# Fewer value-operand instructions in the first block, and a tail with three open units and all finals on VectorE

**Trace summary.** The page is one execution under the profiler, slowest core; times in us unless marked ns, Lnnn a source line. Parts: engine busy times, 40 slices in busy tenths (PEclk is TensorE's granted clock), DMA queues, the critical chain, the costliest instruction groups (busy, mean ns, idle before and its releaser), DMA issues.

```text
span 1035.2 us, 31249 instructions; the slowest of 8 cores (1025.2 to 1035.2 us)
## 1 busy us (share of the span) xinstructions
PE 818.6 (79%) x12525; PEld 801.9 (77%) x12525; DVE 861.0 (83%) x1349; ACT 753.8 (73%) x719; POOL 506.9 (49%) x619
## 2 busy tenths in 40 slices
PE   3966577857566666666969898999989999999595
PEld 2866567757566666666959898999989999999485
DVE  6998999888679777977999999797978969796196
ACT  4887899877877787778869897987879597950011
POOL 2440000790087008700875858583838576687530
PEclk9999899988988999898989998998989999999898
DMA  8996299999999999999999999998999989960000
GB/s 289 316 342 210 75 315 343 323 323 341 345 325 335 330 345 313 344 343 328 311 340 302 342 297 317 304 342 300 304 299 287 340 283 343 304 205 3 1 18 27
DMA packets 43431, 288.58 MB, mean 279 GB/s; under 512 B 5078, under 2 KB 6166, under 8 KB 9622
## 3 DMA queue, kind: packets, MB, share of 16 engines
q1 hardware_dynamic: 43286, 286.58, 83.9%
HBM read 284.43 MB, written 2.13 MB: 277 GB/s over the span
## 4 chain that ended last, share of the span: by engine, by line
DVE 25%; DMA 23%; PE 15%; ACT 15%; issue 13%; POOL 8%; DVEq 1%; ACTq 0%; POOLq 0%; SPq 0%
DMA adjb<-adj 23%; ACT edge L555 9%; DVE cmp L789 7%; DVE m L808 5%; DVE m L802 4%; PE acc L1007 4%; PE acc L1009 4%; PE acc L1031 3%; PE acc L1033 3%; ACT cmp L547 2%; DVE h_own L808 1%; DVE h_own L802 1%; POOL t L1190 1%; PE acc L980 1%; DVE um L725 1%
## 5 line engine op out<-in xcount | busy, mean ns | idle before, releaser
L1031 PE MATMUL acc<-w,m 128*128 128x132 f16 x3520 | 462.9, 229 | 154.7 <-DVE m L808 142.3
L555 ACT ACTIVATE edge<-adjb 128x2048 uint8<-128x2048 f32 x248 | 465.7, 1907 | 63.7 <-DMA adjb<-adj 63.2
L1031 PEld LDWEIGHTS acc<-w,m 128*128 128x128 fp8e4 x3520 | 365.1, 104 | 164.3 <-issue 164.1
L1033 PE MATMUL acc<-w,m 128*128 128x132 f16 x3520 | 463.2, 232 | 0.0
L1033 PEld LDWEIGHTS acc<-w,m 128*128 128x128 fp8e4 x3520 | 356.0, 101 | 1.9 <-issue 1.8
L789 DVE TENSOR_SCALAR cmp<-f1row,nodes 128x512 uint8<-128x512 f32 (+1 forms) x512 | 348.5, 721 | 0.3 <-DVE small L821 0.2
L547 ACT ACTIVATE cmp<-f1row,nodes 128x512 uint8<-128x512 f32 (+1 forms) x256 | 197.6, 825 | 63.0 <-DVE m L808 49.0
L802 DVE SCALAR_TENSOR_TENSOR m<-cmp,edge 128x1024 uint32<-128x1024 uint32 x110 | 143.6, 1306 | 97.8 <-ACT edge L555 77.1
L1137 POOL TENSOR_TENSOR sums<-sums,low 128x528 f32<-128x528 f32 (+1 forms) x12 | 21.6, 1799 | 349.3 <-ACT low L623 348.9
L808 DVE SCALAR_TENSOR_TENSOR m<-edge,m 128x1024 uint32<-128x1024 uint32 x110 | 149.3, 1357 | 0.0
L1007 PE MATMUL acc<-w,m 128*128 128x128 f16 x1184 | 136.0, 219 | 1.1 <-DVE m L896 1.1
(11 more groups left out here) (224 smaller groups left out, 1205.7 us busy)
## 6 DMA issues: line engine op xcount, KB each, us to landing
adjb<-adj SPq DMA_DIRECT2D x248, 1024.0 KB, 13.3
w<-x SPq DMA_DIRECT2D x7, 1024.0 KB, 17.2
w<-adj SPq DMA_DIRECT2D x4, 1024.0 KB, 19.4
feat_own<-adj SPq DMA_DIRECT2D x2, 1024.0 KB, 25.9
pk<-adj SPq DMA_DIRECT2D x2, 1024.0 KB, 25.4
f1row<-f_scratch SPq DMA_DIRECT2D x4, 512.0 KB, 11.6
f1row<-f_scratch SPq DMA_DIRECT2D x8, 256.0 KB, 11.4
w<-x SPq DMA_DIRECT2D x2, 512.0 KB, 4.7
```

The source lines that it names most:

```text
L555: act.activation(edge[:, c % 2, i % 2 * (CH // 2):(i % 2 + 1) * (CH // 2)], half_of(i), ACT.Relu, scale=CLASS_SCALE).then_inc(S["edge_done ...
L1031: pe.matmul(acc[:, i, 0:2 * W], masks1[mask_slot(c)][:, cs].bitcast(F8), w1[:, j, 0, :], start=first, stop=False, skip_group_check=True)
L1033: last = pe.matmul(acc[:, i, 2 * W:4 * W], masks2[mask_slot(c)][:, cs].bitcast(F8), w1[:, j, 1, :], start=False, stop=final, skip_group_ch ...
```

**Starting point.**

| what | value |
|---|---|
| median of 3 runs | 1035.79 us |
| profiled execution | 1036.77 us, its slowest core's span 1035.2 us |
| TensorE (PE) busy | 818.6 us, 79% |
| VectorE (DVE) busy | 861.0 us, 83% |
| ScalarE (ACT) busy | 753.8 us, 73% |
| GpSimd (POOL) busy | 506.9 us, 49% |
| DMA | 288.58 MB, mean 279 GB/s |

**Task.**

```python
h = jnp.maximum(_layernorm(x, axis=-1), 0.0)
feat_1 = h @ a[:F]; feat_2 = h @ a[F:]
e = leaky_relu(feat_1 + feat_2.T, 0.2)
U = softmax(where(adj > 0, e, -9e15), axis=1);  P = 0.5 * U
prop_u = U @ h                                  # first hop
rowsum = jnp.sum(U * P, axis=1)
coe = sigmoid(temp)
xi = h * rowsum[:, None]
feat = coe[2] * (prop_u - xi) + (1 - coe[2]) * (h + prop_u - xi)
feat = sign(feat) * where(abs(feat) > 1e-6, abs(feat) - 1e-6, 0)
pu = U @ feat                                   # second hop
odd = feat - coe[3] * pu
even = pu + odd * rowsum[:, None]
odd = coe[0] * odd + (1 - coe[0]) * h0
return x + coe[1] * even + (1 - coe[1]) * odd
```

**Modification.** First block: VectorE no longer writes the two extra columns (the weight and its square) of each value tile; a new function `columns` makes them once for all tiles, high and low part, in ten small operations. The values come out of VectorE scaled by LO (2^11), ScalarE's `high` copies them with scale 1/LO, and `rest` is one operation that writes the low part straight to `w1`; ScalarE's `lower` is gone. `coefficients` moves from chunk 2 to chunk 14.

Tail: three units (r = 0, 1, 2) are open at once instead of two. All their steps with rj < 7 come first, then their three with rj = 7, then the other units. GpSimd adds rows for r = 0 to 3 ahead of the last block's features instead of 0 to 6; it then does the last first-half combine (VectorE did), and the row and mean additions of all units. VectorE does all eight finals (six before), without the mean additions.

```diff
-POOL_FINALS = 2
+OPEN = 3
-BATCHES = [(r, g) for gs in (range(CPO - 1), range(CPO - 1, CPO)) for r in range(2) for g in gs]
-BATCHES += [(r, g) for r, g in sorted(PACKS) if r >= 2]
+BATCHES = [(r, g) for r, g in sorted(PACKS) if r < OPEN and g < CPO - 1]
+BATCHES += [(r, CPO - 1) for r in range(OPEN)]
+BATCHES += [(r, g) for r, g in sorted(PACKS) if r >= OPEN]
...
+STEPS = [(k, r, rj) for k, r, rj in STEPS if r < OPEN and rj < GROUPS - 1] + \
+        [(k, r, rj) for k, r, rj in STEPS if r < OPEN and rj == GROUPS - 1] + \
+        [(k, r, rj) for k, r, rj in STEPS if r >= OPEN]
...
+            return 4 + 2 * (n % 2) if n < GROUPS else (4, 6, 0, 2)[n % 4]
...
+            return (S["comb_done"], n + 1) if n < GROUPS else (S["v_final_done"], n - GROUPS + 1)
...
 # combine, part 1 (a final)
-                then(eng.tensor_tensor(tb, f_mean[:, :].unsqueeze(1).broadcast_to([P, UT, FO]), spread(empty[:, sl], UT),
-                                       ALU.mult))
-                then(eng.tensor_tensor(row, row, tb, ALU.add))
...
+            if part == 1:
+                eng.wait_ge(S["rows_done"], r + 1)
...
 # ScalarE: high, and lower gone
-                    act.wait_ge(S["v_done"], 3 * (2 * n + s + 1))
-                    act.activation(w1[:, t0:te, s, 0:W], sums[:, n % 2, 0:te - t0, s, :], ACT.Copy).then_inc(S["hi_done"], 1)
-
-            def lower(n):
...
-                    act.activation(w1[:, t0:te, s, W:2 * W], sums[:, n % 2, 0:te - t0, s, :], ACT.Copy, scale=LO)\
-                        .then_inc(S["lo_done"], 1)
+                    act.wait_ge(S["v_done"], 2 * n + s + 1)
+                    act.activation(w1[:, t0:te, s, 0:FO], sums[:, n % 2, 0:te - t0, s, 0:FO], ACT.Copy, scale=1.0 / LO)\
+                        .then_inc(S["hi_done"], 1)
...
 # VectorE: value, rest
+                for s, qs in enumerate((q1, q1p)):
+                    dve.tensor_tensor(sums[:, n % 2, 0:te - t0, s, 0:FO], h_own[:, ts, :], spread(qs[:, ts], te - t0),
+                                      ALU.mult).then_inc(S["v_done"], 1)
...
-                    dve.tensor_tensor(v, v, w1[:, t0:te, s, 0:W], ALU.subtract).then_inc(S["res_done"], 1)
+                    dve.scalar_tensor_tensor(w1[:, t0:te, s, W:W + FO], w1[:, t0:te, s, 0:FO], -LO,
+                                             sums[:, n % 2, 0:te - t0, s, 0:FO], ALU.mult, ALU.add)\
+                        .then_inc(S["lo_done"], 1)
...
+            def columns():
+
+                dve.wait_ge(S["own_done"], NXG)
+                for s, (qs, q0, squares) in enumerate(((q1, q, pr), (q1p, qp, ppr))):
+                    dve.tensor_tensor(squares, qs, q0, ALU.mult).then_inc(S["cols_done"], 1)
+                    dve.tensor_scalar(w1[:, :, s, FO], qs, 1.0 / LO, None, ALU.mult).then_inc(S["cols_done"], 1)
+                for s, squares in enumerate((pr, ppr)):
+                    dve.wait_ge(S["cols_done"], 2 * s + 1)
+                    dve.tensor_scalar(w1[:, :, s, FO + 1], squares, 1.0 / LO, None, ALU.mult).then_inc(S["cols_done"], 1)
+                for s, (qs, squares) in enumerate(((q1, pr), (q1p, ppr))):
+                    for i, column in enumerate((qs, squares)):
+                        dve.wait_ge(S["cols_done"], 6)
+                        dve.scalar_tensor_tensor(w1[:, :, s, W + FO + i], w1[:, :, s, FO + i], -LO, column, ALU.mult,
+                                                 ALU.add).then_inc(S["cols_done"], 1)
+
             value(0)
             mask2(0)
+            columns()
             rest(0)
...
-                if c == 2:
+                if c == CPB - 2:
                     coefficients()
...
 # VectorE: the tail
+            placed = 0
             for k in range(len(BATCHES)):
-                unpack(k)
-                if k == closes[0] + 2:
+                if k == OPEN * CPO + 2:
                     dve.wait_ge(S["f_sum"], 1)
...
-                    combine(dve, GROUPS - 1, "v_comb_chain")
...
+                unpack(k)
+                while k >= UM_SLOTS and placed < GROUPS and unit_steps(placed) <= steps_to(k - UM_SLOTS):
+                    combine(dve, GROUPS + placed, "v_comb_chain")
+                    placed += 1
+            for r in range(placed, GROUPS):
+                combine(dve, GROUPS + r, "v_comb_chain")
...
 # GpSimd: rows, features and combines of the own blocks
                 if b == NB - 1:
-                    for r in range(GROUPS - 1):
+                    for r in range(GROUPS // 2):
                         add_rows(r)
                 features(b)
-                if b < NB - 1:
-                    combine(pool, b - OB, "comb_chain")
-            for r in range(POOL_FINALS):
-                combine(pool, GROUPS + r, "comb_chain")
+                combine(pool, b - OB, "comb_chain")
+            for r in range(GROUPS):
+                if r >= GROUPS // 2:
+                    add_rows(r)
+                add_mean(r)
```

More of the change, by code:

```diff
@@ L103, in steps_to, with unit_steps @@
 def steps_to(k):
-    return sum(1 for step in STEPS if step[0] <= k)
+    return max(d + 1 for d, step in enumerate(STEPS) if step[0] == k)
+def unit_steps(r):
+    return STEPS.index((BATCHES.index((r, CPO - 1)), r, GROUPS - 1)) + 1
 ALPHA, EPS, THRESH = 0.2, 1e-5, 1e-6
@@ L302, in build_program @@
         names = """const_done tr_done ht_done vdots_done f_sb a_in temp_in stats_done aggr_done ve_done seed_done rstd_chain nb_done relu_done own_done sum_done
-            dots_done f_first f1_ps f1_sb f1_out a_row_in gm_chain gm_ps sig_e coef_chain z_done exp_done q_done q2_done v_done hi_done res_done
+            dots_done f_first f1_ps f1_sb f1_out a_row_in gm_chain gm_ps sig_e coef_chain z_done exp_done q_done q2_done v_done hi_done cols_done
             lo_done h_red h_sum edge_done cmp_done act_cmp_done mask_done pack_chain pack_done mm_done half_done  sums_out
@@ L350, in unit_bank @@
         def unit_bank(n):
-            return 4 + 2 * (n % 2)
+            return 4 + 2 * (n % 2) if n < GROUPS else (4, 6, 0, 2)[n % 4]
         def hop2_parts(n):
@@ L388, in then @@
                 eng.wait_ge(S[chain], steps_of[chain])
+            eng.wait_ge(S["taken_done"], 2 * (n + 1))
+            then(eng.tensor_tensor(so, so, lo, ALU.add))
+            eng.sem_inc(S["added_done"], 1)
             if part == 0:
@@ L396, in combine @@
                 then(eng.tensor_tensor(row, row, spread(ki[:, sl], UT), ALU.mult))
-                if r == GROUPS - 1:
-                    eng.wait_ge(xh_in[1], 32)
-                    then(eng.tensor_scalar(tb, xh_of(r)[1], k0, None, ALU.mult))
-                    then(eng.tensor_tensor(row, row, tb, ALU.add))
[L401 to L406, removed]
-                then(eng.tensor_tensor(tb, f_mean[:, :].unsqueeze(1).broadcast_to([P, UT, FO]), spread(empty[:, sl], UT),
-                                       ALU.mult))
[L409 to L412, removed]
             then(eng.tensor_tensor(ta, so[:, :, 0, :], spread(pr[:, sl], UT), ALU.mult))
@@ L590, in high @@
                 for s in range(2):
-                    act.wait_ge(S["v_done"], 3 * (2 * n + s + 1))
-                    act.activation(w1[:, t0:te, s, 0:W], sums[:, n % 2, 0:te - t0, s, :], ACT.Copy).then_inc(S["hi_done"], 1)
-            def lower(n):
-                t0, te = VALUE_TILES[n]
-                for s in range(2):
-                    act.wait_ge(S["res_done"], 2 * n + s + 1)
-                    act.activation(w1[:, t0:te, s, W:2 * W], sums[:, n % 2, 0:te - t0, s, :], ACT.Copy, scale=LO)\
-                        .then_inc(S["lo_done"], 1)
+                    act.wait_ge(S["v_done"], 2 * n + s + 1)
+                    act.activation(w1[:, t0:te, s, 0:FO], sums[:, n % 2, 0:te - t0, s, 0:FO], ACT.Copy, scale=1.0 / LO)\
+                        .then_inc(S["hi_done"], 1)
             high(0)
-            lower(0)
             high(1)
@@ L629, in take_unit @@
                 else:
-                    act.wait_ge(S["step_done"], steps_to(BATCHES.index((n - GROUPS, CPO - 1))))
+                    act.wait_ge(S["step_done"], unit_steps(n - GROUPS))
                 if n < 2:
@@ L643, in _ @@
                 edge_half(2 * c)
-                if c == 2:
-                    lower(1)
                 if c == block_end(b_out) + 1:
@@ L658, in _ @@
                     take_sums(b_out, 0)
-                if 2 <= c < CPB and c % CPX == 0:
-                    lower(c // CPX + 1)
                 if 2 <= c < CPB - CPX and c % CPX == 1:
@@ L833, in _ @@
             dve.wait_ge(S["exp_done"], 2)
-            dve.tensor_scalar(q1, q, HOP1_M, None, ALU.mult).then_inc(S["q_done"], 1)
-            dve.tensor_scalar(q1p, qp, HOP1_M, None, ALU.mult).then_inc(S["q_done"], 1)
+            dve.tensor_scalar(q1, q, HOP1_M * LO, None, ALU.mult).then_inc(S["q_done"], 1)
+            dve.tensor_scalar(q1p, qp, HOP1_M * LO, None, ALU.mult).then_inc(S["q_done"], 1)
             dve.wait_ge(S["q_done"], 4)
@@ L854, in rest @@
```

(39 more changed lines are left out.)

**Forecast.** It took ScalarE with VectorE to pace the first block, and TensorE's hole, then queued finals, to limit the tail. 1035.8 - 4 (first block) - 13 (tail) = 1018.8 us, range 1012 to 1027.

**Effect.** The kernel now needs 1.3% less time.

The changed kernel takes 1024.01 us, the median of 4 runs (1019.4 to 1024.17), against 1037.07 us for the kernel before, measured beside it. The ratio is 0.9866 with a 95% interval of 0.984 to 0.9892: 13.1 us faster, where 17.0 were forecast.

A forecast was written before the change was run, and what follows sets the result against it.

The forecast's parts named there:

- The first block: From 110 to 140 us, fewer ScalarE copies and VectorE operations restart the load stream earlier: 4 us gained.
- the 5 us removed: First block: ScalarE's scaled copies taken away, 1.16 us a pair, four or so; not all comes through, 4 us taken.
- The hole ahead of the feature sum: Tail: TensorE's 11.6 us idle stretch ending at 976.20 with the feature sum; closing it was put at 11 us.
- six more steps: Tail: the third open unit puts six steps of 1.77 us, 10.6 us of TensorE work, before the feature sum.
- the hole closes from both sides: Tail: features start earlier by dropping 10.1 us of GpSimd row additions, and 10.6 us of steps precede the sum: 11 us.
- The lighter VectorE: Tail: VectorE loses a combine and, in each final, two mean operations (about 1.1 us), but does eight finals, not six.
- the combine that leaves VectorE: Tail: VectorE loses the last first-half combine, about 8 us, of which TensorE waits some 3.
- the queued finals: After TensorE's end: finals of 3.3 us each, queued, then limit, giving about 2 us more.
- VectorE and GpSimd slowing each other: Tail: a loss of 1 us, taken off 14 us to leave 13.
- The other side: Tail: GpSimd's 40 us list runs half as long again, end 16 us later; without first-block gain about 1039 us; slower 0.03.

**Why the prediction was mostly right, and where it missed.**

**What made the kernel faster.** The kernel is 13.1 us faster (ratio 0.9866). The main cause is the tail: from the end of the streamed loop to the end of the span it takes 79.3 us instead of 91.8. About half of these 12.5 us comes from closing the 11.6 us in which TensorE waited for the last block's features: with both means against the wait taken back (two open units, the rows of seven units ahead of the last features) TensorE waited 10.0 us again and the stretch took 85.7 us, 6.4 more than in the changed kernel. The other 6.1 us are the last 1.6 us of that wait and, by difference, less work on VectorE behind the feature sum. The first block adds about 4 us (alone it gave 0.9964 of the time before, 4.1 us), and about 3 us go back to a cost that the prediction had not seen. In the mean of the cores of the two traced executions the first 160 of the 256 half chunks are through 3.8 us earlier, the rest of the stream takes 3.4 us longer and the tail 12.5 less: together 12.9.

**The first block: 4 us forecast, 4.1 measured, but mostly from another place.** The argument was that from 110 to 140 us the loads wait for slots that ScalarE and VectorE free (DMA 0.44 busy, ScalarE 29.35 of 30 us), so that what leaves ScalarE there restarts the stream earlier, by less than the 5 us removed since VectorE is nearly as full. The 15th half chunk of the adjacency was through ScalarE 4.2 us earlier, what DMA moved in that window rose from 135 to 171 GB/s, and with this part alone the loop ended 3.4 us earlier. But 3.7 of the 4.2 us arise at once, between the 10th and the 11th half chunk. There the kernel before has the coefficient operations on VectorE, 2.7 us from the first of them to the next mask operation, and ScalarE stands 2.99 us waiting for a mask; with the first block alone changed that wait is 0.30 us. One pair of ScalarE's copies (1.16 us) goes at the same place. From the 11th to the 15th half chunk, where another pair goes, the lead grows by only 0.4 us. The prediction named the move of the coefficients but took the 4 us from ScalarE's 5, so that the size came out right is in part luck. No run moved the coefficients alone; this is read from the traces.

**The hole ahead of the feature sum: 11 us forecast, 11.6 closed, but not worth its length.** That GpSimd would start the last features some 10 us earlier against the loop, and TensorE have six more steps to do, both came true: the features start 1.1 us before the loop's end, not 8.1 behind it, 18 steps stand ahead of the sum and not 12 (five by the third unit, one by the new order of the steps), and of TensorE's waits behind the loop one of 0.5 us is left. The 10.0 us of wait that came back with both means taken away cost 6.4 us at the end of the span. But "the hole closes from both sides" hid that either side is enough. With the row additions moved but two units open the wait was 1.6 us and the stretch 79.7 us; with three units open but the row additions as before, 1.8 us and 80.2 us. The third unit, the more intricate of the two, is worth 0.4 us beside the other. And TensorE's gain is not the kernel's: its last matmul moved 15.6 us towards the loop's end (13.2 us fewer waits, 13.7 before and 0.5 after in the mean of the cores, and by difference 2.4, for which the lower clock behind the hole is the likely cause), but the end of the span only 12.5, because the end is now VectorE's. After TensorE is done the changed kernel needs 13.6 us, the one before 10.5. VectorE's timeline of core 0 in the changed kernel shows the queue of finals, each released by the one before it:

```profile
1004.81 0.69 DVE L396 TENSOR_TENSOR sums<-sums,low 128x512 f32<-128x512 f32 x1 [0.27 <-DVE edge L410]
...
1008.05 0.69 DVE L396 TENSOR_TENSOR sums<-sums,low 128x512 f32<-128x512 f32 x1 [0.27 <-DVE edge L410]
...
1011.28 0.69 DVE L396 TENSOR_TENSOR sums<-sums,low 128x512 f32<-128x512 f32 x1 [0.26 <-DVE edge L410]
...
1014.51 0.69 DVE L396 TENSOR_TENSOR sums<-sums,low 128x512 f32<-128x512 f32 x1 [0.27 <-DVE edge L410]
```

One final each 3.24 us, as forecast (3.3); before it was one each 4.43 us (1025.48 to 1029.91 between the same operation of the last two).

**The lighter VectorE: about 2 us net forecast beside the hole, some 4.5 to 6 measured.** The prediction named 11 us for the hole, some 3 for the combine that leaves VectorE and about 2 for the queued finals; these make 16, and it stated 14, less 1 for VectorE and GpSimd slowing each other. Nothing in it says what takes the 2 us off. Measured, the hole was over-sized and the lighter VectorE under-sized by about as much, so that the tail's total (13 forecast, 12.5 measured) came out by luck. With 10.0 us of the hole back, TensorE's end still came 3.9 us closer to the loop's end (77.4 us, 81.3 before): 1.6 us of that is the shorter hole, and the waits of 1.4 and 1.1 us behind it are gone, since VectorE unpacks at once behind the sum instead of doing a combine of 8 us first. The finals behind TensorE's end needed 8.3 us instead of 10.5. No run took this part alone.

**The step that failed: what GpSimd and VectorE do to each other.** The prediction put 1 us on it, in the tail. The cost was in the own blocks, where the prediction had nothing: the change also moves the addition of the low part to the front of each combine (the diff as shown leaves these lines out), and there GpSimd's 128x512 addition falls on the first of the operations with which VectorE packs masks, ahead of the next masks, which TensorE waits for. Of 160 first pack operations on the 8 cores 50 took over 1.2 us, 14 before (0.68 us is the undisturbed one); 30 of the 50 overlap that addition, none of the 14 does. The stream from half chunk 160 to its end took 354.0 us, not 350.6. With that addition back in its old place and all else as changed, 18 were over 1.2 us and none overlapped it, that stretch took 347.8 us, and the kernel 1019.71 us (0.9842), close to the 1018.8 forecast for the change without this cost. The size of the cost has some play. The five kernels with the early addition took 351.1 to 354.0 us for that stretch, the three without it 347.8 to 350.6; averaged over the cores and four executions each, the old place of the addition is worth 2.6 us. About 3 us is an estimate from these two. What made the other 20 long operations was not looked into. The Trainium skill, "SBUF — State Buffer", section "Who interferes with whom", says that VectorE and GpSimd share one pair of ports, that a VectorE operation with two SBUF inputs needs it against a GpSimd operation that reads SBUF, and that the first to be issued keeps it for its whole instruction. The trace agrees: on core 2 the pack with two inputs, started 0.22 us behind a 1.44 us addition, took 1.77 us, which is the 1.22 us left of the addition and most of its own 0.68.

**The other side.** GpSimd's longer list behind the last features (some 40 us) was named as the way to a slower kernel, with an end 16 us later if it ran half as long again. Half of 40 is 20, and no row gives the 16. It did not come to that: the last row was ready at 1003.14 us on core 0, and the last final, which needs it, began at 1014.51.

**What to carry to other kernels.**

When two edits aim at the same wait, price each alone: here either of them closed an 11.6 us hole to under 2 us, and the second was worth 0.4 to 0.9 us. Follow the gain to the engine that ends last, since TensorE's 15.6 us became 12.5 at the end of the span. When an engine that looks full is relieved, look at which single wait goes: here, by the traces, some 2 us of small operations ahead of a mask gave more of the first block's lead than the copies taken off ScalarE. And read a diff for order changes in helpers that run elsewhere too: a two-input operation of GpSimd moved ahead by a few microseconds costs nothing on GpSimd and about 3 us where it meets the operation of VectorE that TensorE waits for.

**What the runs showed of the hardware.**

A wait of TensorE can cost more than its length. Before, the granted clock was 0.51 of full speed from 969 to 979 us, the 1.2 GHz level, after TensorE had stood idle from 964.6 on, and the two matmuls of the feature sum took 2.04 to 2.05 us on every core; in the changed kernel, with TensorE busy up to them, they took 1.08 us, and the clock from 960 to 980 us was 1.00. Core 0 before:

```profile
969.00:979.00 10.00, 2.80 (x11) 1.61 (x12) 0.65 (x1) 0.00 (x0) 5.64 (x9) 0.51 0.00 0
```

The wait of only 1.6 us, in the kernel with two open units, left the pair at 1.10 us. The Trainium skill, "TensorE: Matmul & The Clock Gate", section "What's actually happening", states that an idle array falls to 1.2 GHz, half of its 2.4; the trace agrees with 0.51.

VectorE's unpacking is slower beside GpSimd too. Core 0 before, with GpSimd busy on 128x256 additions and then idle, the last three unpacking operations of two batches:

```profile
995.69 2.15 DVE L896 TENSOR_SCALAR adjb<-h_own 128x512 uint32<-128x512 uint32 x3
...
999.44 1.08 DVE L896 TENSOR_SCALAR adjb<-pk 128x512 uint32<-128x512 uint32 x3
```

Three operations take 2.15 us beside GpSimd and 1.08 us without it, though each has one input. GpSimd's last final before that stretch ended at 997.23 us. In the changed kernel GpSimd is busy for 15.95 of the 20 us from 980 on, 10.54 before, so VectorE meets more of this there; what it costs in the tail was not tried.
